# Expert outputs of a small MoE, gated on VectorE and added into DRAM by the scatter

## The chip, the cores and the metric

One core of a Trainium2 chip runs the whole kernel, in fp32. The metric is the device time in microseconds of one launch, as the median of several runs. Engine names in the views: PE is TensorE (PEld its weight loads), DVE VectorE, ACT ScalarE, POOL GpSimd, SP SyncE, which only issues DMAs here.

## The reference

Images are cut into 64 patch tokens each and joined with 77 text tokens: 16 sequences of 141 tokens, 2256 tokens of width 192. A two-directional Mamba block is added to them, and then a layer of 8 experts, of which each token uses two. What the change touches is that last layer (in shortened form):

```
xa   = layernorm(h)                                  # h: (2256, 192), the residual
s    = relu(xa @ Wr1.T + br1) @ Wr2.T + br2          # (2256, 8)
two experts with the highest s; gate = softmax over these two
out  = h + sum over the two experts e of
           gate[e] * (relu(xa @ W1[e].T + b1[e]) @ W2[e].T + b2[e])
```

## The kernel before

The program is written engine by engine, with semaphores between them. Up to about 1000 us it computes the embedding and the Mamba block; its result is `h`, in SBUF as 94 partitions x 24 x 192 (token = 94 j + p). The normalised rows go to the DRAM table `normalised` (`xr`), 2256 rows of 768 bytes behind a row of zeros.

Routing (L1235 to L1304, all on VectorE, with small products on TensorE): ranks of the scores, the position of each token in the list of its expert (lists are padded to multiples of 128), and from these two index tables, `row_from` (the row that a slot reads) and `row_to` (the row that its result goes to). A token has two results, so `expert_outputs` (`ys`) has two rows for each token, and spare rows for empty slots. SP meanwhile loads all expert weights into SBUF (`load_home`).

Then 43 tiles (`ETILES`) of 128 slots, in bodies of four (`UN`), a loop over bodies on each engine:

- POOL: `gather(t + 3)` copies a column of indices (L1392) and issues an indirect DMA that fetches 128 rows into `xg` (L1395). Then `scatter(t)` waits for the tile's output, copies its indices (L1400) and issues the indirect DMA to `ys` (L1403).
- TensorE: `turn_rows(t)` transposes the rows (L940), `second_layer(t - 1)` (L949), `first_layer(t)` (L958).
- VectorE: `copy_rows(t)` (L1339), `copy_out(t - 1)` adds b2 on the way out of PSUM (L1345), `fetch(t + 1)` reads the expert's number and copies its weights from `home` (L1333, L1335). In tiles 1 to 3 `gates(0)` to `gates(2)` compute the shares of the two experts.
- ScalarE: `relu_tile` (L611).

The order on each engine is that of the program text; no scheduler moves it. After the last scatter has landed, SP and ScalarE load both rows of every token (L387, L624, four quarters of two parts each), ScalarE multiplies the second by its share (L631), VectorE multiplies and adds the first (L1370) and adds the second (L1378), and SP stores each quarter of the output (L393). Times below call L85 what belongs to no line of its own, such as the waits at the end.

## Time and profile before

| | us |
|---|---|
| median of 3 runs | 1281.33 |
| lowest and highest | 1280.33, 1283.54 |
| the profiled execution | 1285.37 |
| its span in the profile | 1283.6 |
| TensorE busy | 1024.4 (80%) |
| VectorE busy | 1015.3 (79%) |
| ScalarE busy | 773.5 (60%) |
| POOL busy | 556.5 (43%) |

The durations below come from the profiled execution, whose times count from the start of its span. Busy time of an engine leaves out waits, semaphore instructions and the issuing of DMAs from SP; an indirect DMA on POOL is counted, as POOL itself makes its descriptors. The clock is the share of full speed (2.4 GHz) that TensorE was granted; 0.50 is 1.2 GHz. The window from 1010 us to 1032 us lies in the routing, that from 1060 us to 1235 us in the tiles, and from 1257 us on the two outputs are loaded and summed.

### The profile page before, as it was taken

The page shows a single profiled execution, that of the slowest core. Times are in us where ns is not written, and L with a number is a line of the kernel's source. Part 1 is how long each engine was busy: PE and PEld are TensorE (multiplying, and loading weights), DVE is VectorE, ACT ScalarE, POOL GpSimd, SP SyncE. Part 2 cuts the span into 40 slices and gives each one's busy share as a digit, 9 for nine tenths or more (in the row PEclk, how much of TensorE's full clock was granted, in tenths as well). Part 3 has the DMA queues.
Part 4 walks back from the last instruction along what each step waited for, and adds up shares of the span by engine and source line. Part 5 has one row for each costly group of instructions (what it writes and reads, how often), then busy time and mean ns, then how long its engine had stood idle before and what let it go on. Part 6 is the DMA issues. An engine that isn't in the chain of part 4 may idle for free.

```text
span 1283.6 us, 18395 instructions
## 1 busy us (share of the span) xinstructions
PE 1024.4 (80%) x6422; PEld 922.1 (72%) x6422; DVE 1015.3 (79%) x879; ACT 773.5 (60%) x2101; POOL 556.5 (43%) x275
## 2 busy tenths in 40 slices
PE   3867887997987888889698888856687369999990
PEld 3745776877777787777677778656677269999990
DVE  1775999899989989979998997999875655445444
ACT  0366897778689687777968868865561113333332
POOL 0002554355544445445554454553442245565640
PEclk9866989987998998899899889888799579999995
DMA  7130232222322223322232221232324411111116
GB/s 203 42 147 0 73 135 85 73 75 77 124 84 81 73 73 111 111 73 76 72 103 91 100 73 73 91 128 74 120 85 126 128 25 41 40 40 40 40 37 166
DMA packets 38733, 109.33 MB, mean 85 GB/s; under 512 B 7420, under 2 KB 25379, under 8 KB 30467
## 3 DMA queue, kind: packets, MB, share of 16 engines
q1 hardware_dynamic: 30752, 97.16, 23.1%
q0 software_dynamic: 4128, 8.46, 2.4%
q10 hardware_dynamic: 3779, 2.74, 0.9%
q8 instruction: 44, 0.72, 0.2%
q14 instruction: 30, 0.25, 0.1%
HBM read 99.29 MB, written 8.27 MB: 84 GB/s over the span
## 4 chain that ended last, share of the span: by engine, by line
PE 34%; issue 23%; DVE 19%; POOL 14%; ACT 5%; ACTq 2%; DMA 2%; SPq 0%; DVEq 0%; POOLq 0%
POOL work L1418 14%; DVE work L1107 9%; PE px L949 7%; PE px L758 6%; DVE px L1094 5%; PE pg L958 5%; PE px L958 4%; PE pg L670 3%; PE pg L705 2%; ACTq L404 2%; ACT work L500 2%; PE pg L785 1%; DMA work<-expert_outputs 1%; PE px L940 1%; PE pg L795 1%
## 5 line engine op out<-in xcount | busy, mean ns | idle before, releaser
L1418 POOL TENSOR_TENSOR work<-work 128x1974 f32<-128x1974 f32 x96 | 419.7, 4372 | 555.1 <-DVE work L1113 555.1
L758 PE MATMUL px<-work,ident 128*128 128x141 f32 x3072 | 441.5, 307 | 64.4 <-POOL work L1418 64.4
L1107 DVE TENSOR_TENSOR_SCAN work<-work,px 128x2256 f32<-128x2256 f32 x96 | 465.4, 4848 | 34.4 <-ACT work L500 28.5
L500 ACT ACTIVATE work<-acts,negA 128x140 f32<-128x140 f32 x1536 | 473.0, 399 | 17.7 <-DVE work L1107 17.4
L758 PEld LDWEIGHTS px<-work,ident 128*128 128x128 f32 x3072 | 431.2, 212 | 69.9 <-issue 69.9
L1094 DVE TENSOR_TENSOR px<-acts,work 128x2256 f32<-128x2256 f32 x96 | 241.2, 2513 | 3.1
L670 PE MATMUL pg<-xT,work 96*128 (+1 forms) x368 | 107.1, 438 | 27.3 <-ACT acts L457 13.2
L670 PEld LDWEIGHTS pg<-xT,work 96*128 96x128 f32 x368 | 72.2, 206 | 52.7 <-issue 36.5
L611 ACT ACTIVATE acts<-pg,acts 128x128 f32<-128x128 f32 x132 | 38.8, 365 | 103.5 <-PE pg L958 103.5
L949 PE MATMUL px<-acts 128*128 128x192 f32 x516 | 93.0, 330 | 0.0
L949 PEld LDWEIGHTS px<-acts 128*128 128x128 f32 x516 | 81.6, 190 | 3.2 <-ACT acts L611 0.3
L1403 POOL DMA_INDIRECT expert_outputs<-acts,xp_w x43 | 65.4, 1521 | 35.3 <-POOL xp_w L1400 35.3
L611 ACT ACTIVATE acts<-px,acts 128x128 f32<-128x128 f32 x126 | 37.0, 365 | 65.7 <-PE px L958 65.7
L1333 DVE COPY acts<-work 96x1536 f32 x43 | 41.3, 960 | 39.7 <-DVE acts L1345 38.2
L753 PE MATMUL px<-acts,diagD 128*128 128x141 f32 x192 | 45.3, 320 | 28.4 <-DVE acts L1131 28.3
L705 PE MATMUL pg<-upad,diag_conv 128*128 128x282 f32 x240 | 62.0, 411 | 6.6 <-ACT acts L443 5.7
L1345 DVE TENSOR_TENSOR acts<-px,acts 128x192 f32<-128x192 f32 x43 | 15.4, 358 | 65.2 <-PE px L949 65.1
L958 PE MATMUL pg<-acts 96*128 96x128 f32 x528 | 65.0, 282 | 0.5 <-DVE acts L1339 0.5
L958 PEld LDWEIGHTS pg<-acts 96*128 96x128 f32 x528 | 64.0, 198 | 1.2 <-DVE acts L1339 1.2
L753 PEld LDWEIGHTS px<-acts,diagD 128*128 128x128 f32 x192 | 34.3, 203 | 42.5 <-DVE acts L1131 33.4
L742 PE MATMUL pg<-out_w,acts 128*94 128x192 f32 x252 | 46.2, 340 | 22.4 <-DVE h L1140 18.0
L705 PEld LDWEIGHTS pg<-upad,diag_conv 128*128 128x128 f32 x240 | 45.3, 193 | 21.5 <-ACT acts L443 8.9
(166 smaller groups left out, 1018.3 us busy)
## 6 DMA issues: line engine op xcount, KB each, us to landing
work<-bc_rows SPq DMA_DIRECT2D x64, 1128.0 KB, 8.4
work<-in_W2b SPq DMA_DIRECT2D x8, 579.0 KB, 10.4
work<-in_W1T SPq DMA_DIRECT2D x8, 576.0 KB, 9.9
work<-in_patches SPq DMA_DIRECT2D x1, 2304.0 KB, 16.9
work<-expert_outputs SPq DMA_DIRECT2D x4, 360.0 KB
work<-expert_outputs ACTq DMA_DIRECT2D x4, 360.0 KB
out<-h SPq DMA_DIRECT2D x4, 360.0 KB
normalised<-acts SPq DMA_DIRECT2D x2, 480.0 KB
```

Source lines behind the costliest of these rows:

```text
L500: last = nc.scalar.activation(rows[:, n, t0:t1], delta[:, s, m, b * L + t0:b * L + t1], ACT.Exp, scale=negA[:, d, m, n:n + 1])
L611: last = nc.scalar.activation(mid[:, s % 2, f, :], pair[s % 2][:, bank, ST * (f - fs[0]):ST * (f - fs[0] + 1)], ACT.Relu, bias=w2[s % 2][: ...
L670: last = nc.tensor.matmul(dst[:, half, 0:HG], in_w[0:KD, d, c, 128 * m:128 * (m + 1)], xT[0:KD, c, bass.ds(g * GT + half * HG, HG)], start ...
L705: last = nc.tensor.matmul(dst[:, half, 0:HG], diag_conv[:, m, k, :], upad[:, m, 2 * half:2 * half + 2, o:o + L], start=(k == 0), stop=(k = ...
L753: nc.tensor.matmul(dst, diagD[:, d, m, :], us[:, d, m, b * L:(b + 1) * L], start=(m == 0), stop=False, skip_group_check=True)
L758: last = nc.tensor.matmul(dst, ident[:, :], X[:, k % 3, n * L:(n + 1) * L], start=False, stop=(n == NS - 1), skip_group_check=True)
L949: last = nc.tensor.matmul(px[:, 2 + s % 2, 0:D], mid[:, s % 2, f, :], w2[s % 2][:, D * f:D * (f + 1)], start=(f == 0), stop=(f == FM - 1))
L958: last = nc.tensor.matmul(pair[s % 2][:, 2 * f // FM, ST * (f % (FM // 2)):ST * (f % (FM // 2) + 1)], w1[s % 2][0:KD, c, 128 * f:128 * (f ...
L1094: nc.vector.tensor_tensor(by_state(inc), du[:, s, m, b * L:(b + 1) * L].unsqueeze(1).to_broadcast([128, NS, L]), by_state(bc[:, b % 2, 0, ...
L1107: nc.vector.tensor_tensor_scan(x, dec, add, 0.0, ALU.mult, ALU.add).then_inc(scan_d, 1)
L1403: pool.indirect_dma_start(ys, bass.IndirectOffsetOnAxis(to_now[:, s:s + 1], 0), ye[:, s], None).then_inc(ye_st[s], 16)
L1418: nc.gpsimd.tensor_tensor(x, x, bc[:, b % 2, 1, 0:CM * L], ALU.mult).then_inc(hc_pool, 1)
```

## The change

`ys` goes. A DRAM tensor `sums` (`acc`) of 2256 rows holds `h` before the tiles begin, with 128 more rows for empty slots, and the scatter of a tile adds to it (`compute_op=ALU.add`); both results of a token go to the same row. The gates are normalised before the index tables and stored beside the normalised rows, so a gathered row has 200 columns (`RW`), the last 8 of them the token's gates. VectorE copies the column of the tile's expert (`gate_now`) and multiplies the tile's output by it. Two scatters must not add to the same row at once, so each waits for the one before it. At the end one DMA copies `sums` to the output; the loads, scalings and adds of the end go.

```diff
-        xr = nc.dram_tensor("normalised", (1 + TOK, D), F32, kind="Internal").ap()
-        ys = nc.dram_tensor("expert_outputs", (ER + ETILES * ST, D), F32, kind="Internal").ap()
+        xr = nc.dram_tensor("normalised", (1 + TOK, RW), F32, kind="Internal").ap()
+        acc = nc.dram_tensor("sums", (TOK + ST, D), F32, kind="Internal").ap()
@@ SP, early
+            sp.dma_start(xr[0:1, D:RW], zeros[0:1, 0:NE]).then_inc(xa_st, 16)
+            sp.dma_start(acc[TOK:TOK + ST, :], zeros[:, :]).then_inc(acc_st, 16)
@@ SP, behind store_xa(18, NT)
+            sp.wait_ge(h_add, 4 * NG)
+            for p0, p1 in PARTS:
+                sp.dma_start(acc[0:TOK, :].rearrange("(j p) d -> p j d", p=TP)[p0:p1], h[p0:p1]).then_inc(acc_st, 16)
+            sp.wait_ge(gate_rdy, 1)
+            for p0, p1 in PARTS:
+                    sp.dma_start(xr[1:1 + TOK, D:RW].rearrange("(j p) e -> p j e", p=TP)[p0:p1], gate[p0:p1]).then_inc(xa_st, 16)
             for s in range(UN):
                 sp.wait_ge(ye_st[s], 16 * uses(s))
-            for q in range(4):
-                for p0, p1 in PARTS:
-                    sp.dma_start(yq[q][p0:p1, 0], ys[1:1 + TOK, :].rearrange("(j p) d -> p j d", p=TP)
-                                 [p0:p1, QT * q:QT * (q + 1)]).then_inc(ld_y[q][0], 16)
-            for q in range(4):
-                sp.wait_ge(moe_add, q + 1)
-                js = slice(QT * q, QT * (q + 1))
-                for p0, p1 in PARTS:
-                    sp.dma_start(out.rearrange("b t d -> (b t) d").rearrange("(j p) d -> p j d", p=TP)[p0:p1, js], h[p0:p1, js]).then_inc(stored, 16)
-            sp.wait_ge(stored, 16 * 4 * 2)
+            sp.dma_start(out.rearrange("b t d -> b (t d)"), acc[0:TOK, :].rearrange("(b t) d -> b (t d)", b=BATCH)).then_inc(stored, 16)
@@ ScalarE, at the end
-            for s in range(UN):
-                act.wait_ge(ye_st[s], 16 * uses(s))
-            for q in range(4):
-                for p0, p1 in PARTS:
-                    act.dma_start(yq[q][p0:p1, 1], ys[1 + TOK:1 + 2 * TOK, :].rearrange("(j p) d -> p j d", p=TP)
-                                  [p0:p1, QT * q:QT * (q + 1)]).then_inc(ld_y[q][1], 16)
-            act.wait_ge(share_rdy, 1)
-            for q in range(4):
-                act.wait_ge(ld_y[q][1], 16 * 2)
-                for j in range(QT):
-                    y1 = yq[q][0:TP, 1, j, :]
-                    last = nc.scalar.activation(y1, y1, ACT.Copy, scale=share[0:TP, 1, QT * q + j:QT * q + j + 1])
-                last.then_inc(scaled, 1)
@@ VectorE, routing
             then_next(nc.vector.memset(ones_j[0:TP], 1.0))
+            dve.wait_ge(r_exp, 1)
+            then_next(nc.vector.tensor_tensor(gt, gt, rk, ALU.mult))
+            then_next(nc.vector.tensor_reduce(rowsum[0:TP], gt, AX.X, ALU.add))
+            then_next(nc.vector.reciprocal(rowsum[0:TP], rowsum[0:TP]))
+            nc.vector.tensor_tensor(gt, gt, by_j(rowsum[0:TP]), ALU.mult).then_inc(gate_rdy, 1)
             dve.wait_ge(cnt_mm, 1)
...
-            then_next(nc.vector.tensor_tensor(row_to, row_to, row_from, ALU.add))
+            then_next(nc.vector.scalar_tensor_tensor(row_to, row_from, -1.0, row_to, ALU.add, ALU.add))
             then_next(nc.vector.tensor_copy(row_to_i, row_to))
-            then_next(nc.vector.tensor_scalar(row_to, row_from, float(TOK), -float(TOK), ALU.is_gt, ALU.mult))
-            then_next(nc.vector.tensor_tensor(row_from, row_from, row_to, ALU.add))
@@ VectorE, fetch
+                dve.wait_ge(ld_x[s], 16 * (i + 1))
+                nc.vector.tensor_copy(gate_now[:, s % 2:s % 2 + 1], xg[:, s, bass.ds(e + D, 1)]).then_inc(gate_cp, 1)
@@ VectorE, copy_out
-                nc.vector.tensor_tensor(ye[:, s], px[:, 2 + s % 2, 0:D], w2[s % 2][:, EW2:EW2 + D], ALU.add).then_inc(ye_cp, 1)
+                nc.vector.tensor_tensor(ye[:, s], px[:, 2 + s % 2, 0:D], w2[s % 2][:, EW2:EW2 + D], ALU.add).then_inc(ye_sum, 1)
+                dve.wait_ge(ye_sum, t + 1)
+                dve.wait_ge(gate_cp, t + 1)
+                nc.vector.tensor_scalar(ye[:, s], ye[:, s], gate_now[:, s % 2:s % 2 + 1], None, ALU.mult).then_inc(ye_cp, 1)
@@ VectorE, tiles
-                    if first and s > 0:
-                        gates(s - 1)
@@ VectorE, at the end
-            def add_first(q):
-                dve.wait_ge(ld_y[q][0], 16 * 2)
-                for j in range(QT * q, QT * (q + 1)):
-                    last = nc.vector.scalar_tensor_tensor(h[0:TP, j, :], yq[q][0:TP, 0, j - QT * q, :], share[0:TP, 0, j:j + 1],
-                                                          h[0:TP, j, :], ALU.mult, ALU.add)
-                last.then_inc(first_add, 1)
-
-            def add_second(q):
-                dve.wait_ge(first_add, q + 1)
-                dve.wait_ge(scaled, q + 1)
-                js = slice(QT * q, QT * (q + 1))
-                nc.vector.tensor_tensor(h[0:TP, js, :], h[0:TP, js, :], yq[q][0:TP, 1], ALU.add).then_inc(moe_add, 1)
@@ POOL, gather
+                need(pool, gate_cp, t - UN + 1)
+                apart(pool)
@@ POOL, scatter
-                pool.indirect_dma_start(ys, bass.IndirectOffsetOnAxis(to_now[:, s:s + 1], 0), ye[:, s], None).then_inc(ye_st[s], 16)
+                if s > 0:
+                    pool.wait_ge(ye_st[s - 1], 16 * (i + 1))
+                else:
+                    need(pool, ye_st[UN - 1], 16 * i)
+                apart(pool)
+                pool.indirect_dma_start(acc, bass.IndirectOffsetOnAxis(to_now[:, s:s + 1], 0), ye[:, s], None,
+                                        compute_op=ALU.add).then_inc(ye_st[s], 16)
@@ POOL, ahead of the first gather
-            pool.wait_ge(xa_st, 16 * 9)
+            pool.wait_ge(xa_st, 16 * 12)
             pool.wait_ge(idx_rdy, 1)
+            pool.wait_ge(acc_st, 16 * 3)
```

The program's order on POOL, second tile of a body in the loop, before. An ISA row is an instruction that only waits or counts, `xp_w` is the memory of the indices, `acts` that of `xg` and `ye`:

```order
L1392 ISA [waits xg_tr]
L1392 COPY xp_w<-xp_w 128x1
L1393 REGISTER_ALU
L1395 DMA acts<-normalised,xp_w 128x192 [waits from_cp]
L1398 REGISTER_ALU
L1400 ISA [waits ye_cp]
L1400 COPY xp_w<-xp_w 128x1
L1403 DMA expert_outputs<-acts,xp_w 10017x192 [waits to_cp]
```

The same place now:

```order
L1348 ISA [waits xg_tr,gate_cp]
L1348 COPY xp_w<-xp_w 128x1
L1349 REGISTER_ALU
L1351 DMA acts<-normalised,xp_w 128x200 [waits from_cp]
L1354 REGISTER_ALU
L1356 ISA [waits ye_cp]
L1356 COPY xp_w<-xp_w 128x1
L1360 ISA [waits to_cp]
L1364 DMA sums<-acts,xp_w 2384x192 [waits ye_st0]
```

Gather and scatter keep their order; the gather waits for `gate_cp` too, and the scatter for the landing of the scatter before it (`ye_st0`).

VectorE in the same loop, one tile, before (`px` is PSUM, `dbl` holds the numbers of the experts, `work` the weights):

```order
L1339 COPY acts<-px 96x256 [waits xg_tr]
L1345 TENSOR_TENSOR acts<-px,acts 128x192 [waits ye_st1,e_mm]
L1332 ISA [waits ye_cp]
L1332 TENSOR_LOAD dbl
L1332 ISA x2
L1333 ISA
L1333 COPY acts<-work 96x1536
L1335 ISA
L1335 COPY acts<-work 128x1350
```

and now:

```order
L1311 COPY acts<-px 96x256 [waits xg_tr]
L1317 TENSOR_TENSOR acts<-px,acts 128x192 [waits ye_st1,e_mm]
L1320 TENSOR_SCALAR acts<-acts,xp_w 128x192 [waits gate_cp,ye_sum]
L1302 ISA [waits ye_cp]
L1302 TENSOR_LOAD dbl
L1302 ISA x2
L1303 ISA
L1303 COPY acts<-work 96x1536
L1305 ISA
L1305 COPY acts<-work 128x1350
L1307 ISA [waits ld_x3]
L1307 COPY xp_w<-acts 128x1
```

The multiplication stands between the tile's output and the fetch of the next weights, and the copy of the gate (L1307), which waits for its gather, between those weights and the copy of the next turned rows.

## Rows read from the trace of the kernel before

**Rows 1.** Windows view; busy time of each engine, granted clock, DMA share, GB/s.

```profile
1010.00:1032.00 22.00, 4.17 (x48) 3.39 (x48) 21.16 (x33) 0.00 (x0) 10.07 (x3) 0.50 0.00 0
1060.00:1235.00 175.00, 175.00 (x1360) 172.51 (x1359) 87.45 (x147) 62.78 (x214) 104.30 (x144) 1.00 0.14 40
...
1257.00:1283.60 26.60, 0.00 (x0) 0.00 (x0) 13.31 (x28) 8.73 (x24) 0.00 (x0) 0.50 0.83 196
```

**Rows 2.** Groups by line, 1060 to 1235 us: count | busy, mean ns | idle before.

```profile
L1403 POOL DMA_INDIRECT expert_outputs<-acts,xp_w x36 | 56.1, 1558 | 29.6 <-POOL xp_w L1400 29.6
...
L1345 DVE TENSOR_TENSOR acts<-px,acts 128x192 f32<-128x192 f32 x36 | 12.9, 358 | 53.6 <-PE px L949 53.6
```

**Rows 3.** Timeline of POOL, one tile: start us, us, instruction, idle before.

```profile
1148.68 0.20 POOL L1392 COPY xp_w<-xp_w 128x1 uint32 x1
1149.67 0.98 POOL L1395 DMA_INDIRECT acts<-normalised,xp_w  x1 [0.79 <-POOL xp_w L1392]
1150.91 0.18 POOL L1400 COPY xp_w<-xp_w 128x1 uint32 x1 [0.25 <-DVE acts L1345]
1151.92 1.57 POOL L1403 DMA_INDIRECT expert_outputs<-acts,xp_w  x1 [0.82 <-POOL xp_w L1400]
```

**Rows 4.** Timeline of DVE and PE over the same tile.

```profile
1150.30 0.36 DVE L1345 TENSOR_TENSOR acts<-px,acts 128x192 f32<-128x192 f32 x1 [1.41 <-PE px L949]
...
1151.61 0.96 DVE L1333 COPY acts<-work 96x1536 f32 x1 [0.94 <-DVE acts L1345]
...
1152.48 0.87 DVE L1335 COPY acts<-work 128x1350 f32 x1
...
1152.78 0.38 PE L940 MATMUL px<-ident,acts 128*96 128x128 f32 x2
...
1153.28 0.41 DVE L1339 COPY acts<-px 96x256 f32<-96x256 f32 x1
...
1155.00 1.17 PE L958 MATMUL px<-acts 96*128 96x128 f32 x9
```

**Rows 5.** Timeline of POOL and DVE, last tiles but one.

```profile
1245.18 1.19 POOL L1403 DMA_INDIRECT expert_outputs<-acts,xp_w  x1 [0.84 <-POOL xp_w L1400]
1245.38 0.87 DVE L1335 COPY acts<-work 128x1350 f32 x1
```

**Rows 6.** Tile view of expert_outputs: the scatter, ns min/median/max, and landing.

```profile
L1403 POOL DMA_INDIRECT expert_outputs<-acts,xp_w x43: 985/1562/1587, 1048.8 to 1254.6; - x43
...
DMA to landing us min/median/max: 2.3/2.9/3.2
```

**Rows 7.** DMA issues of the whole run: the gather, median us to landing.

```profile
acts<-normalised,xp_w POOLq DMA_INDIRECT x43, 2.7
```

**Rows 8.** Chain that ended last, in order of time, 1250 to 1284 us.

```profile
1253.08 0.37 DVE acts L1345
...
1254.59 2.35 DMA expert_outputs<-acts,xp_w
...
1276.99 1.89 DVEq L85
```

**Rows 9.** Windows view of two stretches in which transfers set the pace.

```profile
990.00:995.00 5.00, 3.38 (x15) 2.76 (x16) 2.03 (x8) 1.48 (x3) 0.00 (x0) 0.50 1.05 305
1261.00:1264.00 3.00, 0.00 (x0) 0.00 (x0) 0.39 (x2) 0.06 (x1) 0.00 (x0) 0.50 1.14 204
```

**Rows 10.** Timeline of DVE: routing stretch and the first tiles.

```profile
1007.49 0.35 DVE L1253 COPY upad<-px 94x192 f32<-94x192 f32 x1 [0.67 <-PE px L921]
...
1032.13 0.18 DVE L1302 TENSOR_SCALAR xp_w<-xp_w 128x43 f32<-128x43 f32 x1
...
1032.59 0.18 DVE L1304 CAST xp_w<-xp_w 128x43 uint32<-128x43 f32 x1
...
1050.16 0.34 DVE L1314 TENSOR_TENSOR upad<-upad 94x192 f32<-94x192 f32 x1
```

**Rows 11.** DMA queues: packets, MB, share of 16 engines.

```profile
q10 hardware_dynamic: 3779, 2.74, 0.9%
```

More of the change, by code:

```diff
@@ L59 @@
 EW1, EW2 = 2 * FF, FM * D + FM
-ER = 1 + 2 * TOK
-QT = NT // 4
+RW = D + NE
 IDB = 64
@@ L162, in fusion_kernel @@
         piece = cutter(xp_w.rearrange("p d m x -> p (d m x)"), 2 * MD * XP)
-        share = piece(2, NT)
+        gate_now = piece(2)
         row_to, row_from = piece(ETILES), piece(ETILES)
@@ L183, in fusion_kernel @@
         piece = item_buf(DU, 1)
-        xg, ye = piece(UN, D), piece(UN, D)
-        xgT = item_buf(DELTA, 1)(2, 2, ST)
-        piece = cutter(work[:, :], 4 * 2 * QT * D)
-        yq = [piece(2, QT, D) for _ in range(4)]
+        xg = piece(UN, RW)
+        piece = item_buf(DELTA, 1)
+        xgT, ye = piece(2, 2, ST), piece(UN, D)
         px = ctx.enter_context(nc.psum_tensor("px", [128, 6, 512], F32))
@@ L232, in fusion_kernel @@
         ye_st = [sem(f"ye_st{i}") for i in range(UN)]
-        ld_y = [[sem(f"ld_y{i}{b}") for b in range(2)] for i in range(4)]
-        first_add, scaled, hot_pool = sem("first_add"), sem("scaled"), sem("hot_pool")
+        hot_pool, acc_st, gate_rdy, gate_cp, ye_sum = (
+            sem("hot_pool"), sem("acc_st"), sem("gate_rdy"), sem("gate_cp"), sem("ye_sum"))
         from_cp, to_cp = sem("from_cp"), sem("to_cp")
-        moe_add, stored = sem("moe_add"), sem("stored")
+        stored = sem("stored")
         block = ctx.enter_context(nc.Block())
@@ L1395, in gather, with scatter @@
                 pool.indirect_dma_start(xg[:, s], None, xr, bass.IndirectOffsetOnAxis(from_now[:, s:s + 1], 0)).then_inc(ld_x[s], 16)
-            def scatter(t, s):
+            def scatter(i, t, s):
                 pool.wait_ge(ye_cp, t + 1)
@@ L1407, in tiles @@
                     gather(i * UN + s + UN - 1, (s + UN - 1) % UN)
-                    scatter(i * UN + s, s)
+                    scatter(i, i * UN + s, s)
             def mult_c(it, k):
@@ L1439, in _ @@
             for s in range(REST):
-                scatter(BODIES * UN + s, s)
+                scatter(BODIES, BODIES * UN + s, s)
 def kernel(**inputs):
```

42 lines of the change are left out of this document (11 added, 31 removed).

## The prediction

> **What bounds the kernel now.** I read the windows first, because the change touches three stretches and leaves the scan (everything before 1000 us) alone. In the expert stretch TensorE is busy for all of the 175 us at the full granted clock, level 1.00, while the DMA share is 0.14 [rows 1]. The groups by line say the same from the other side: VectorE's L1345 waits 53.6 us in total, and always for TensorE [rows 2]. There are 36 scatters in those 175 us, so a tile takes 175/36 = 4.86 us, and a piece of work on another engine costs nothing as long as its own round stays below that. The tail is of another kind: from 1257 us on TensorE is idle and the DMA share is 0.83 [rows 1]. The chain that ended last runs through L1345 (ends 1253.45), the last scatter (lands 1256.94), the loads of the expert outputs and the last add (VectorE is done at 1276.99 + 1.89 = 1278.88), up to the end of the span at 1283.6 [rows 8]. The third stretch is the routing before the tiles, where VectorE works alone and no DMA moves, share 0.00 [rows 1].
>
> The engine to look at is POOL. Its round in one tile is read off [rows 3]: copy 0.20, 0.79 to the gather's issue, issue 0.98, 0.25 to the next copy, copy 0.18, 0.82 to the scatter's issue, issue 1.57, ending at 1153.49. That is 4.81 us of 4.86: nearly full, and the change adds to it. But 0.59 us of it is no work. The scatter's issue takes 985 ns at best and 1562 in the median [rows 6], and the long ones lie on VectorE's two weight copies: the copies run from 1151.61 to 1153.35 [rows 4], the issue ends 0.14 us behind them. Near the end an issue that began later, at 1245.18, took only 1.19 us, and again ended 0.12 us behind the copy (1245.38 + 0.87 = 1246.25) [rows 5]. So a POOL that falls behind by half a microsecond loses less to the copies and catches itself. Its true need is 4.81 - 0.59 = 4.22 us.
>
> **The tail (removed and added).** Removed: sixteen loads, 24 scalings on ScalarE, 24 + 4 adds on VectorE, eight stores of the output. Kept: a path from the last expert output to its landing. From 1253.45 to 1256.94 it is 3.49 us [rows 8]. Added to it: one multiplication of 128 x 192 by the gate. L1345 does as many elements from PSUM in 0.36 us [rows 4]; with the step between two dependent VectorE instructions I take 0.4. Then the adding scatter must read its destination in DRAM before it writes. No row shows that. The plain scatter lands 2.35 - 0.98 = 1.37 us behind its issue [rows 6, 8]; the gather, which does read DRAM, 2.7 - 0.98 = 1.72 us [rows 3, 7]. Bounds of the extra: 0 (the read overlaps) and 1.7 (a whole gather's landing in series). I take the middle, 0.9, so 2.3 us in all.
>
> The copy DRAM to DRAM moves 2256 x 768 bytes = 1.73 MB. Rates where transfers set the pace are 305 GB/s and 204 GB/s [rows 9]; nothing here has DRAM on both sides, so I bound it by 305 (5.7 us) and by half of 204, as if each byte counted twice (17.0 us), and take the slower measured one, being nearest to a transfer that loads both sides: 1.73/204 = 8.5 us. Around it stands what surrounds the last store now: from 1278.88 to 1283.6 are 4.7 us [rows 8], of which the last quarter of the output, 0.43 MB at 204 GB/s, is 2.1, so 2.6 us fixed. Sum: 1253.45 + 0.4 + 3.49 + 0.9 + 0.1 (SP's wait) + 8.5 + 2.6 = 1269.4, against 1283.6: **-14.2 us**.
>
> **The routing stretch.** The four operations that normalise the gates come ahead of the wait for the counts. The first of them took 0.34 us in the tiles; four with steps of 0.04 between them are 1.5, and VectorE was idle there for 0.67 us, so +0.85 [rows 10]. Two operations of the index chain go, L1302 and L1303, which filled 1032.13 to 1032.59: -0.45 [rows 10]. Together **+0.4 us**. What leaves the tiles (gates(0) to gates(2)) I put at nothing. The two stores of h (1.73 MB) and the two stores of gates (2256 pieces of 32 bytes) queue on SP behind the weight loads, which end before 1010; no DMA moves from there to 1032 [rows 1]. At 204 GB/s h is down at 1018.5. Pieces on the queue with the smallest ones take 0.009 x 16 x 1283.6 / 3779 = 0.049 us each [rows 11]; 2256/16 = 141 per engine, 6.9 us, makes 1025.4, and POOL asks at 1032.8, when L1304 is done [rows 10]. What hides them are the index operations of VectorE, with 7 us to spare; the cost is nothing.
>
> **The tiles on VectorE.** A multiplication (0.4) and a one-column copy of the gate (0.2, more than its wait and its 128 elements should need) go ahead of the copy of the turned rows (L1339). That began at 1153.28 and ended at 1153.69; TensorE takes it up at 1155.00 [rows 4]. Slack 1.3 against 0.6 added: nothing. Without the slack it would be 0.6 x 43 = 26 us. The gate copy also waits for its gather, issued at 1149.67 and landed by 1152.4; the transposes of that tile start one period after 1152.78 at 1157.6, and the gate copy comes behind them: slack over 5 us.
>
> **The tiles on POOL.** Two more waits and two more increments per tile. A wait with an increment and a register instruction has at most the 0.25 us ahead of L1400 [rows 3]; two make 0.5 at most and 0.2 as I take it, for most of that gap is VectorE's result still arriving. 4.22 + 0.2 = 4.4 (4.7 at worst), below 4.86: nothing. The gather's rows grow from 768 to 800 bytes, with as many pieces. The new wait for the scatter before holds POOL only ahead of the next scatter's issue, and behind POOL only later gathers queue. Issue end to next issue start is 3.25 us now (1148.68 to 1151.92) [rows 3], against a landing of 2.3: nothing.
>
> **Sum.** -14.2 + 0.4 = -13.8 us. The profiled execution took 1285.4 us; it is 4 us above the median of the runs, 1281.3. So the profiled one would come to 1271.6 and the median to **1267.5**. A measurement of this kernel can tell about 0.3%, 3.8 us, from no change. By the bounds of copy (5.7 to 17.0) and read (0 to 1.7) this case alone runs from 1264 to 1277.
>
> **Rivals.** *The issue gets longer.* No row shows what POOL needs to issue an adding scatter; gather and plain scatter both take 0.98 where nothing is in the way [rows 3, 6]. Half as long again, 1.47, makes POOL's round 4.42 + 0.49 = 4.9; twice as long 5.4. At 5.2 POOL lags 0.34 us a tile, 13.6 over 40 tiles, of which the gather's lead (1157.6 - 1152.4 = 5.2 us) is free until TensorE starves; the last three tiles have no gather (1.97 us each) and give most of that lead back. TensorE starves by 13.6 - 5.2 = 8.4, about +9 in all: 1276.5. For it: POOL is the fullest engine after TensorE, and VectorE's new multiplication is one more thing to get in its way. Against: the 0.59 us reserve.
> The Trainium skill ("Collectives: The Full Stack", section "The bandwidth ceiling: the fold count and why AG ≠ RS ≠ AR") says that an add in the DMA engines is slow because it needs two source reads, two read descriptors per chunk. Applied to the issue that is this rival; the plain scatter here cannot show it.
>
> *The wait becomes the chain.* Scatters now stand in single file: landing l, then 0.82 to the next issue, then 0.98 of issue. That round passes 4.86 as soon as l is over 3.06 us, eats the gain at (13.8/42 = 0.33) l = 3.4, and makes the kernel slower by more than 0.3% above 3.5. At three times the plain landing, l = 4.1, it is 5.9 us a tile: 42 x 1.04 + 1.8 (the last landing) - 13.8 = +32, 1313. For it: the read-modify-write of 128 rows is the one thing that no row here times, it repeats 43 times, and in single file nothing is given back at the end. Against: it would have to take more than twice the 1.37 us of the plain one.
>
> *The stores ahead of the tiles are late.* If 32-byte pieces take three times the mean, 141 x 0.147 = 20.7 us, they are down at 1039.2, and the first gather waits for them instead of leaving at 1032.8: -13.8 + 6.4 = -7.4, 1273.9.
>
> **Chances.** Forecast 0.58; longer issue 0.15 (0.11 still faster, 0.03 same, 0.01 slower); single file 0.22 (0.02, 0.03, 0.17); late stores 0.05. Faster 0.76, same 0.06, slower 0.18. The range starts at the forecast's low end, 1264, and goes up to 1285 so that only the slow single file and the forecast's fringe are out.
>
> **What would show it.** Right: tiles still 4.86 us apart and TensorE at 100% there; the scatter landing near 2.3 us behind its issue; POOL's L1403 successor starting 0.8 us behind its index copy; one DMA at the end of about 11.1 us from issue to the end of the span. Wrong: idle time of POOL ahead of the scatter put down to the earlier scatter's DMA, tiles over 5 us apart, TensorE idle ahead of its transposes, or a copy that takes over 17 us.

## The result, and the profile after

| | before | after |
|---|---|---|
| median of the runs (7 of each) | 1283.54 | 1278.0 |
| lowest and highest | 1280.33, 1285.03 | 1277.21, 1281.86 |
| the profiled execution's span | 1283.6 | 1280.0 |

The ratio is 0.9961, with an interval of 0.9946 to 0.9977: the change makes the kernel 0.4% faster, 5 us, where 13.8 us were forecast. 1278.0 us lies inside the range that was given, 1264 to 1285, but above the 1277 that the bounds of the forecast's own terms reach. In the profiled executions the difference splits at three moments: the first tile's transposes, VectorE's last output, and SP's first DMA of the end.

| us | before | after | difference |
|---|---|---|---|
| start to the first transposes | 1038.65 | 1038.43 | -0.2 |
| the tiles: first transposes to VectorE's last output | 214.79 | 225.72 | **+10.9** |
| last output to SP's first DMA | 3.63 | 8.38 | +4.75 |
| from there to the end of the span | 26.53 | 7.47 | -19.1 |

The end gives what it was meant to, and the tiles take most of it back. Windows view of after, with the columns of [rows 1]:

```profile
1010.00:1032.00 22.00, 4.16 (x48) 3.39 (x48) 21.16 (x33) 0.00 (x0) 10.07 (x3) 0.50 0.20 48
1060.00:1235.00 175.00, 169.84 (x1300) 165.68 (x1299) 97.96 (x205) 60.29 (x205) 117.58 (x134) 1.00 0.26 38
```

TensorE was busy for all 175 us before [rows 1]; now it idles for 5.2, and its weight loads, which come first, wait longer still. The groups by line of the same 175 us of after say for what (count | busy us, mean ns | idle before):

```profile
L1364 POOL DMA_INDIRECT sums<-acts,xp_w x34 | 67.7, 1990 | 32.2 <-POOL xp_w L1356 30.2 <-DVE xp_w L1307 2.0
...
L1351 POOL DMA_INDIRECT acts<-normalised,xp_w x33 | 34.9, 1059 | 26.2 <-POOL xp_w L1348 25.4 <-DVE acts L1320 0.8
...
L1348 POOL COPY xp_w<-xp_w 128x1 uint32 (+1 forms) x34 | 28.3, 832 | 0.0
...
L926 PE MATMUL px<-ident,acts 128*96 128x128 f32 x68 | 13.7, 283 | 5.2 <-DMA acts<-normalised,xp_w 5.0
...
L1320 DVE TENSOR_SCALAR acts<-acts,xp_w 128x192 f32<-128x192 f32 x34 | 11.9, 351 | 1.2
L1356 POOL COPY xp_w<-xp_w 128x1 uint32 (+1 forms) x33 | 8.2, 248 | 0.0
L926 PEld LDWEIGHTS px<-ident,acts 128*96 128x96 f32 x68 | 6.7, 126 | 7.8 <-DMA acts<-normalised,xp_w 7.8
```

The scatter's index copy, which waits for the tile's output, had this line before:

```profile
L1400 POOL COPY xp_w<-xp_w 128x1 uint32 (+1 forms) x36 | 6.6, 183 | 12.8 <-DVE acts L1345 12.8
```

TensorE's transposes (L926) wait for the gather. 34 scatters fit where 36 did: a tile takes 175/34 = 5.15 us, not 4.86. The gather itself lands as fast as it did, 2.7 us after its issue in the median in both kernels ([rows 7], and the DMA issues of after below), so it is issued late. Before, POOL stood 12.8 us ahead of L1400 until VectorE had the tile's output, 0.36 us a tile; now it waits 0.0 at the same place (L1356), so POOL is the engine that is never free. Its scatter's record is 1990 ns in the mean, against 1558 [rows 2], and the gather's index copy (L1348), 0.20 us before [rows 3], takes 832 ns. In the first tile the scatter began 1.3 us behind VectorE's output, from the 13th on some 6.6: that is how far POOL fell behind before TensorE began to wait for it. The timeline shows the scatter and that index copy, POOL first and then VectorE's copies of the weights in the same tiles of after (start us, us):

```profile
1148.86 2.37 POOL L1364 DMA_INDIRECT sums<-acts,xp_w  x1 [0.91 <-POOL xp_w L1356]
1150.67 0.77 POOL L1348 COPY xp_w<-xp_w 128x1 uint32 x1
1152.23 1.01 POOL L1351 DMA_INDIRECT acts<-normalised,xp_w  x1 [0.80 <-POOL xp_w L1348]
1153.24 0.20 POOL L1356 COPY xp_w<-xp_w 128x1 uint32 x1
1154.42 1.61 POOL L1364 DMA_INDIRECT sums<-acts,xp_w  x1 [0.98 <-POOL xp_w L1356]
1155.46 0.78 POOL L1348 COPY xp_w<-xp_w 128x1 uint32 x1
```

```profile
1148.77 0.96 DVE L1303 COPY acts<-work 96x1536 f32 x1 [0.95 <-DVE acts L1320]
1149.64 0.87 DVE L1305 COPY acts<-work 128x1350 f32 x1
...
1153.57 0.96 DVE L1303 COPY acts<-work 96x1536 f32 x1 [0.96 <-DVE acts L1320]
1154.44 0.88 DVE L1305 COPY acts<-work 128x1350 f32 x1
```

Read the scatter by when POOL's next instruction starts, since its record overlaps that. The second one began 0.85 us into VectorE's first copy, and POOL went on 1155.46 - 1154.42 = 1.04 us later. The first began 0.09 us into a copy, and POOL went on after 1.81: it stood until that copy ended at 1149.73, and then needed 0.94. And in both cases the index copy behind an adding scatter takes 0.77, where 0.20 stood behind a plain one. POOL's own work in a tile, steps between its instructions included, is now 1.04 + 0.77 + 0.79 + 1.01 + 0.20 + 0.95 = 4.76 us of TensorE's 4.86, so only 0.1 us is left for being held.

The end of after, from the chain of waits, and SP's copy from the timeline:

```profile
1254.24 5.10 DMA sums<-acts,xp_w
...
1260.14 3.60 DMA sums<-acts,xp_w
...
1264.51 3.53 DMA sums<-acts,xp_w
```

```profile
1268.81 1.57 POOL L1364 DMA_INDIRECT sums<-acts,xp_w  x1 [2.53 <-DMA sums<-acts,xp_w]
1272.53 0.62 SPq L392 DMA_DIRECT2D out<-sums  x1
```

The last scatters stand in single file, 4.3 us apart; the last output was there at 1264.15 and its scatter began at 1268.81. The copy itself is short. DMA issues of after, in KB each and us to landing, then the landing of all 43 scatters (source view of L1364):

```profile
out<-sums SPq DMA_DIRECT2D x1, 1692.0 KB, 7.0
...
acts<-normalised,xp_w POOLq DMA_INDIRECT x43, 2.7
```

```profile
DMA to landing us min/median/max: 3.5/4.0/5.1
```

An adding scatter lands 1.2 us later than a plain one at best (3.5 against 2.3, [rows 6]). The DMA view of a stretch that holds the transfers of one scatter, before (1153 to 1155.2 us) and after (1150 to 1153.2 us):

```profile
DMA packets 48, 0.10 MB, mean 45 GB/s; under 512 B 16, under 2 KB 32, under 8 KB 48
```

```profile
DMA packets 144, 0.10 MB, mean 31 GB/s; under 512 B 16, under 2 KB 144, under 8 KB 144
```

For the same bytes there are three times the packets: 128 of one row each (768 bytes), where the plain scatter had 32 for its 128 rows.

### The profile page after: what moved, and what is told of

Read it like the earlier page. It is cut to its first block, busy times and chain, and to the rows that moved or that the text cites. A ratio compares the mean times of both kernels' runs of the same rounds, so it can differ in the third digit from the quotient of the medians.

```text
span 1280.0 us, 18601 instructions
## 1 busy us (share of the span) xinstructions
PE 1026.3 (80%) x6422; PEld 921.0 (72%) x6422; DVE 1018.1 (80%) x929; ACT 765.2 (60%) x2077; POOL 581.5 (45%) x275
## 3 DMA queue, kind: packets, MB, share of 16 engines
q10 hardware_dynamic: 1403, 1.01, 0.3%
## 4 chain that ended last, share of the span: by engine, by line
issue 31%; POOL 21%; DVE 20%; PE 18%; ACT 5%; ACTq 2%; DMA 1%; POOLq 1%; DVEq 0%
POOL work L1380 14%; DVE work L1093 9%; PE px L744 6%; DVE px L1080 5%; PE pg L656 3%; POOL xp_w L1348 3%; POOL acts L1351 2%; PE pg L691 2%; ACTq L403 2%; ACT work L499 2%; PE pg L771 1%; DMA sums<-acts,xp_w 1%; POOL xp_w L1356 1%; POOL sums L1364 1%; PE pg L781 1%
## 5 line engine op out<-in xcount | busy, mean ns | idle before, releaser
L1364 POOL DMA_INDIRECT sums<-acts,xp_w x43 | 83.7, 1947 | 46.0 <-POOL xp_w L1356 35.8
L610 ACT ACTIVATE acts<-pg,acts 128x128 f32<-128x128 f32 x132 | 38.9, 365 | 105.8 <-PE pg L944 105.8
L610 ACT ACTIVATE acts<-px,acts 128x128 f32<-128x128 f32 x126 | 37.1, 365 | 73.9 <-PE px L944 73.9
L1351 POOL DMA_INDIRECT acts<-normalised,xp_w x43 | 46.3, 1077 | 35.1 <-POOL xp_w L1348 32.7
```

Of the source, the lines that this page charges most:

```text
L610: last = nc.scalar.activation(mid[:, s % 2, f, :], pair[s % 2][:, bank, ST * (f - fs[0]):ST * (f - fs[0] + 1)], ACT.Relu, bias=w2[s % 2][: ...
L1364: pool.indirect_dma_start(acc, bass.IndirectOffsetOnAxis(to_now[:, s:s + 1], 0), ye[:, s], None, compute_op=ALU.add).then_inc(ye_st[s], 16)
```

## Experiments

All ratios are to the kernel before, which ran on the same chip. Stage is the second row of the table above, "to SP" the third, both from the one profiled execution. The first transposes lie between 1033.2 and 1040.2 us in these profiles, although the scan ahead of them is the same, so the stages tell the kernels apart better than the medians do. The edits are to the changed kernel.

| run | median us | ratio, interval | stage | to SP |
|---|---|---|---|---|
| the changed kernel | 1278.0 | 0.9961, 0.9946-0.9977 | 225.7 | 8.4 |
| plain_in_file | 1263.9 | 0.9837, 0.9812-0.9862 | 214.9 | 3.7 |
| add_own_rows | 1271.4 | 0.9906, 0.9889-0.9922 | 218.4 | 4.8 |
| plain_own_rows | 1264.6 | 0.9849, 0.9832-0.9865 | 214.5 | 3.6 |
| no_multiply | 1268.8 | 0.9879, 0.9863-0.9896 | 214.4 | 5.9 |
| psum_twice | 1271.1 | 0.9898, 0.9857-0.9938 | 215.1 | 7.6 |
| gate_on_act | 1271.8 | 0.9914, 0.9879-0.9949 | 227.8 | 7.1 |
| w2_on_act | 1269.5 | 0.9893, 0.9855-0.9930 | 215.1 | 5.4 |
| idx_on_dve | 1267.1 | 0.9866, 0.9835-0.9897 | 214.6 | 5.5 |
| mul_after_copies | 1287.1 | 1.0026, 1.0005-1.0047 | 234.1 | 8.9 |
| mul_after_idx | 1269.1 | 0.9881, 0.9856-0.9906 | 215.6 | 5.9 |
| idx_gate | 1266.2 | 0.9860, 0.9835-0.9885 | 214.3 | 5.7 |
| both | 1265.6 | 0.9864, 0.9839-0.9889 | 214.9 | 5.7 |
| plain_pad_copy | 1265.2 | 0.9849, 0.9820-0.9879 | 214.7 | 3.7 |
| plain_pad_add | 1272.7 | 0.9916, 0.9896-0.9936 | 223.6 | 3.8 |
| w_on_act | 1287.8 | 1.0044, 1.0018-1.0071 | 235.7 | 4.8 |

### The addition, the wait and the multiplication, one at a time

**plain_in_file** leaves the addition out, so that a later row overwrites an earlier one:

```diff
-                pool.indirect_dma_start(acc, ..., ye[:, s], None, compute_op=ALU.add).then_inc(ye_st[s], 16)
+                pool.indirect_dma_start(acc, ..., ye[:, s], None).then_inc(ye_st[s], 16)
```

> The changed kernel with compute_op taken off the scatter: it writes instead of adding (so the residual and the first of a token's two results are overwritten), and still waits for the scatter before it. Theory A (an adding scatter costs POOL more to issue, and POOL's round of 5.15 us a tile sets the pace): the scatter's issue falls from 1.9 back to about 1.56 us, tiles are 4.86 to 4.9 us apart, TensorE is 100% busy in them, the scatter lands 2.9 us after it starts, and the whole is 13 to 15 us faster than the changed kernel (about 1264). Rival B (the waits in single file and their instructions on POOL make the round long): tiles stay above 5.1 us, gain under 4 us.

**add_own_rows** keeps the addition and drops the wait; so that no two scatters meet, each result gets a row of its own, which leaves out the sum over the experts; the index tables are again those of before.

```diff
-                if s > 0:
-                    pool.wait_ge(ye_st[s - 1], 16 * (i + 1))
-                else:
-                    need(pool, ye_st[UN - 1], 16 * i)
-                apart(pool)
...
-        acc = nc.dram_tensor("sums", (TOK + ST, D), F32, kind="Internal").ap()
+        acc = nc.dram_tensor("sums", (1 + 2 * TOK + ETILES * ST, D), F32, kind="Internal").ap()
```

> The scatter still adds, but every slot has a row of its own (a larger tensor, index tables as before the change), so the wait for the scatter before it is taken out (the sums of a token's two results are left out, only the first 2256 rows are copied out). Theory A: tiles stay at 5.1 us or more and TensorE keeps starving; only the end gets shorter, since the last three scatters no longer wait 2.5 to 3.1 us each: 3 to 4 us faster than the changed kernel (about 1274.5). Rival B: tiles go back to 4.9 us, 13 us or more faster.

**plain_own_rows** has both edits.

> Both at once: plain scatter, own rows, no wait between scatters (sums left out). What stays of the change are the gates on VectorE, the stores ahead of the tiles and the one copy at the end. Theory A: nearly the time of the plain scatter in single file, at most 1 us less, 1263. Rival B: much of the gain comes only here. Rival C (VectorE's multiplication and gate copy crowd POOL): tiles stay above 5 us even here.

**no_multiply** leaves out the weighting by the gates:

```diff
-ALU.add).then_inc(ye_sum, 1)
-                dve.wait_ge(ye_sum, t + 1)
-                dve.wait_ge(gate_cp, t + 1)
-                nc.vector.tensor_scalar(ye[:, s], ye[:, s], gate_now[:, s % 2:s % 2 + 1], None, ALU.mult).then_inc(ye_cp, 1)
+ALU.add).then_inc(ye_cp, 1)
```

> The changed kernel without VectorE's multiplication by the gate (left out; the gate column is still copied). Theory A: POOL's issue and round stay within 0.1 us of 1.9 and 5.15; 0.5 to 2 us faster, 1277. Rival C: tiles back to 4.9 us, 10 us faster.

Leaving out the addition gives most: the kernel takes 1263.9 us, 14.1 less (1.2% by the ratios), and the tiles are back at 214.9. Groups by line of plain_in_file, 1060 to 1235 us:

```profile
L1364 POOL DMA_INDIRECT sums<-acts,xp_w x36 | 51.8, 1440 | 34.4 <-POOL xp_w L1356 34.4
...
L926 PE MATMUL px<-ident,acts 128*96 128x128 f32 x72 | 13.8, 273 | 0.0
...
L1348 POOL COPY xp_w<-xp_w 128x1 uint32 x36 | 7.3, 202 | 0.0
```

36 scatters again, the index copy back at 202 ns, and no idle time ahead of the transposes. The wait costs little by itself: between the two plain kernels it makes no difference. With the addition its removal takes 7.3 of 10.9 us out of the tiles, which lies between what I expected (nothing) and its rival (all of it), since it is 0.13 us a tile on an engine without reserve (28.5 us of idle time ahead of 35 scatters, 0.81 each, where after has 32.2 ahead of 34, 0.95). Without the multiplication the tiles are at pace as well, against my expectation of 0.5 to 2 us. So three different small reliefs each repair the same thing, in whole or for the most part, which says that POOL is just past its limit, not which of the three is to blame.

### Is it the multiplication's own hold on POOL, or the delay it makes?

Two theories were left: that the multiplication, from SBUF to SBUF, holds POOL itself, or that it only shifts the scatter against VectorE's copies. **psum_twice** does the sum from PSUM a second time in the place of the multiplication (the weighting is left out, the delay stays). **gate_on_act** multiplies on ScalarE, nothing left out. **w2_on_act** copies the second layer's weights on ScalarE, nothing left out. **idx_on_dve** copies both index columns on VectorE, a tile ahead for the gather, so that POOL only issues DMAs; nothing left out.

```diff
# psum_twice
-                nc.vector.tensor_scalar(ye[:, s], ye[:, s], gate_now[:, s % 2:s % 2 + 1], None, ALU.mult).then_inc(ye_cp, 1)
+                nc.vector.tensor_tensor(ye[:, s], px[:, 2 + s % 2, 0:D], w2[s % 2][:, EW2:EW2 + D], ALU.add).then_inc(ye_cp, 1)
# gate_on_act, ahead of relu_tile(t), for t - 1
+                nc.scalar.activation(ye[:, s], ye[:, s], ACT.Copy, scale=gate_now[:, s % 2:s % 2 + 1]).then_inc(ye_cp, 1)
# w2_on_act, behind relu_tile(t), for t + 1
+                nc.scalar.activation(w2[s % 2], home[:, bass.ds(e, 1), EW1:]..., ACT.Copy).then_inc(w2_rdy, 1)
# idx_on_dve: in fetch, and in copy_out
+                    nc.vector.tensor_copy(from_now[:, s:s + 1], row_from_i[:, bass.ds(t + UN, 1)]).then_inc(from_cp, 1)
+                nc.vector.tensor_copy(to_now[:, s:s + 1], row_to_i[:, bass.ds(t, 1)]).then_inc(to_cp, 1)
```

> The multiplication by the gate is replaced by the sum out of PSUM done a second time (the gating is left out): the tile's output is ready as late as with the multiplication, but VectorE reads PSUM and not SBUF alone. Theory L (the multiplication itself, an operation from SBUF to SBUF, stops POOL for its 0.33 us): behaves like the kernel without it, tiles from first transpose to last output 214 to 216 us, ratio to the kernel before 0.987 to 0.989. Theory P (what hurts is that output and weight copies come 0.4 us later against POOL's work): stays at 223 to 227 us, ratio 0.995 to 0.997.

> ScalarE does the multiplication by the gate; all else as in the changed kernel, nothing left out. The output is ready some 0.6 us later than without gating. Theory L: 214 to 216 us of tiles, the end as without the multiplication (5.9 us from the last output to the copy's issue, 7.5 to the end), ratio 0.987 to 0.99. Theory P: 223 us or more.

> ScalarE copies the second weights (128 x 1350), VectorE only the first; nothing left out. Of the 1.83 us a tile in which VectorE copies from SBUF to SBUF 0.87 go. If POOL's round is long because its scatter's issue is held up by these copies, the issue falls from 1.99 to 1.6 us, the round to 4.86, the tiles to 215 us, 10 us less than the changed kernel. If the round is POOL's own work alone, nothing changes. ScalarE's own load (0.9 for the register, 1.4 for the copy, 2.2 for relu, of 4.86) should just fit; if not, TensorE waits for it and it is slower.

> VectorE copies the two index columns a tile, POOL only issues DMAs; nothing left out. POOL's round loses two copies and the steps to and from them, over 1 us of 5.15, so it falls far below 4.86: tiles 215 us, the last three scatters wait only for one another (5 to 6 us from the last output to the copy's issue), 12 us less than the changed kernel, ratio 0.987. If instead VectorE's two more copies come in TensorE's way, tiles stay above 218 us.

Both theories fell. gate_on_act has no multiplication on VectorE and its profiled tiles took 227.8 us; psum_twice has the whole delay and 215.1. gate_on_act's ten runs lie from 1265.4 to 1283.9 us: one program, and by these times at pace in some executions and not in others (the one profiled took 1283.7). What these kernels differ in is where POOL's instructions begin against VectorE's copies. An issue that began in the first copy let POOL go on 0.90 to 0.97 us behind the end of that copy: in after 1.81 us from its start when it began 0.09 in, 1.38 at 0.52, 1.04 at 0.85; in no_multiply 1.33 at 0.56. In after the two copies stand back to back, so this could as well be 0.14 us behind the end of both. w2_on_act, whose second copy is on ScalarE, decides it: POOL goes on 1.34 us after the start, 0.91 behind the end of the first copy, with no second one there. Its timeline, POOL and VectorE:

```profile
1142.95 0.96 DVE L1319 COPY acts<-work 96x1536 f32 x1 [0.97 <-DVE acts L1335]
1143.48 1.91 POOL L1379 DMA_INDIRECT sums<-acts,xp_w  x1 [0.91 <-POOL xp_w L1371]
...
1144.82 0.77 POOL L1363 COPY xp_w<-xp_w 128x1 uint32 x1
```

One at 0.94 in after, just inside the second copy, took 1.70. So there is a window, some 0.6 to 0.93 us into the first copy, in which POOL keeps up, and no_multiply and w2_on_act have nearly all of their scatters there or just ahead (0.52 to 0.87). psum_twice keeps up at another place: from 1085 us on its scatters begin clear of both copies (1.03 to 1.05 us each), nearly 4 us behind their output, and what the copies hold is the gather's issue, by less:

```profile
1141.52 0.96 DVE L1303 COPY acts<-work 96x1536 f32 x1 [0.97 <-DVE acts L1320]
1142.09 1.30 POOL L1351 DMA_INDIRECT acts<-normalised,xp_w  x1 [0.79 <-POOL xp_w L1348]
```

Why each kernel ends at its place was not tried. In after 12 of the 34 scatters from 1060 to 1235 us began 0.07 to 0.16 us into the first copy, where the hold is longest; that VectorE's copies follow POOL there, once TensorE waits for gathers, fits, but is not shown.

idx_on_dve takes both index copies out of POOL's round, and beats the kernel before and the changed one: 1267.1 us. It also tries the single file. Groups by line, 1060 to 1235 us:

```profile
L1367 POOL DMA_INDIRECT sums<-acts,xp_w x36 | 75.0, 2084 | 54.7 <-DMA sums<-acts,xp_w 51.5 <-DVE xp_w L1310 3.1
...
L926 PE MATMUL px<-ident,acts 128*96 128x128 f32 x72 | 13.8, 273 | 0.0
```

Each scatter now waits 1.4 us for the one before it, 36 still fit, and TensorE waits for nothing: the single file by itself is inside 4.86 us. The scatters add here as in the changed kernel, with the same packets and landings (4.1 us in the median), so it is not their transfers that delay the tiles.

### Moving the scatter behind the copies

If only holds in the scatter's issue mattered, the scatter should go behind the copies. **mul_after_copies** moves the multiplication there; **mul_after_idx** adds idx_on_dve to it; **idx_gate** is idx_on_dve with gate_on_act, **both** is idx_on_dve with w2_on_act. Nothing is left out in any of them.

```diff
-                dve.wait_ge(ye_sum, t + 1)
-                dve.wait_ge(gate_cp, t + 1)
-                nc.vector.tensor_scalar(ye[:, s], ...).then_inc(ye_cp, 1)
...
                 nc.vector.tensor_copy(w2[s % 2], ...).then_inc(w_rdy, 1)
+                if not isinstance(t, int) or t > 1:
+                    multiply(t - 2, (s - 2) % UN)
```

> The changed kernel with nothing left out; only the place of the multiplication moves, from ahead of VectorE's two weight copies to behind them. The scatter's issue waits for the multiplication, so it now begins behind both copies. Theory (an issue that begins while VectorE runs a weight copy is held until that copy ends and then needs 0.91 us; nothing else makes POOL's round too long): the issues take 1.0 to 1.1 us whatever the phase, POOL's round needs 4.76 us of 4.86, the tiles stay at TensorE's pace: from the first tile's transposes to the last output 214.5 to 216 us (225.7 in the changed kernel), ratio to the kernel before 0.986 to 0.990. Rival A (each multiplication and its semaphores on VectorE cost the same wherever they stand): 222 us or more, ratio above 0.994. Rival B (the adding scatter itself is too long for the period, the phase only adds noise): POOL's round stays above 5.0 us, ratio above 0.994. As the output is ready for the scatter some 1.8 us later, the end can get no shorter than in the changed kernel, except that scatters which aren't late don't queue there: 5 to 8 us from last output to the copy's issue.

> As the run before, and both index copies of POOL on VectorE, so that POOL only issues DMAs. Theory: POOL has some 2 us of reserve in each tile; stage 214.5 to 215.5, the last scatters less in single file; ratio 0.984 to 0.988. Against the index copies on VectorE alone (0.9866) the difference should be at most 0.002, since the tiles already ran at TensorE's pace there. Rival (VectorE becomes the full engine: multiplication, gate and two index columns behind the copies delay the turned rows): TensorE waits for VectorE, stage over 218.

> Both index copies on VectorE and the multiplication by the gate on ScalarE. The kernel with the multiplication on ScalarE alone spread over 1265 to 1284 us, in either mode of POOL. Theory (that spread is POOL at the edge of its round): with the index copies gone from POOL its 10 runs stay together, within 4 us, at 1264 to 1268; stage 214.5 to 215.5; ratio 0.984 to 0.988. Rival (the spread comes from ScalarE's place in the chain, not from POOL): the spread stays above 10 us.

> Both index copies on VectorE, and the copy of the second layer's weights on ScalarE. Theory: TensorE already sets the pace with the index copies moved, so the second step gives nothing: stage 214.5 to 215.5, ratio 0.985 to 0.988 (0.9866 with the index copies alone). Rival (VectorE's copies still cost the scatters something that shows in the time): ratio 0.983 or less.

My expectation of mul_after_copies was wrong: it is slower than the kernel before. Its timeline, POOL and VectorE:

```profile
1151.18 1.01 POOL L1359 DMA_INDIRECT acts<-normalised,xp_w  x1 [0.80 <-POOL xp_w L1356]
1152.19 1.03 POOL L1364 COPY xp_w<-xp_w 128x1 uint32 x1
1152.21 0.97 DVE L1303 COPY acts<-work 96x1536 f32 x1 [0.95 <-DVE acts L1321]
...
1157.55 1.03 DVE L1303 COPY acts<-work 96x1536 f32 x1 [0.95 <-DVE acts L1321]
1157.80 1.59 POOL L1364 COPY xp_w<-xp_w 128x1 uint32 x1
1158.50 0.84 DVE L1305 COPY acts<-work 128x1350 f32 x1
```

The scatter's index copy, 0.20 us when free, ends at 1153.22, 0.04 behind VectorE's copy, and at 1159.39, 0.05 behind the second one. The hold is not the scatter's alone: it hits the index copies and the gather's issue as well. POOL works 4.76 us of 4.86 and the copies take 1.8 of them, so a shift only chooses which instruction is hit. With the index copies gone from POOL the same order runs near TensorE's pace (mul_after_idx, 215.6). idx_gate stays within 1264.1 to 1269.2 us over its 4 runs, 5 us where 4 were expected, and gate_on_act spread over 18 us in ten. Once POOL has its reserve, nothing further is seen: both, idx_gate and idx_on_dve are within each other's intervals.

### Is POOL's time enough, and are the copies what holds it?

**plain_pad_copy** and **plain_pad_add** leave the addition out and put filler on POOL behind each scatter; **w_on_act** copies both weights on ScalarE, nothing left out.

```diff
# plain_pad_copy
+                nc.gpsimd.tensor_copy(zeros[:, 0:96], zeros[:, 96:192])
# plain_pad_add
+                nc.gpsimd.tensor_tensor(zeros[:, :], zeros[:, :], zeros[:, :], ALU.add)
# w_on_act: in ScalarE's loop, and not on VectorE
+                nc.scalar.activation(w1[s % 2]..., home[0:KD, bass.ds(e, 1), 0:EW1]..., ACT.Copy).then_inc(w_rdy, 1)
+                nc.scalar.activation(w2[s % 2], home[:, bass.ds(e, 1), EW1:]..., ACT.Copy).then_inc(w2_rdy, 1)
```

> The scatter no longer adds (the residual and the first of a token's two results are overwritten, so the sum is left out), and a small copy of zeros on POOL (128 x 96) follows each scatter's issue, of perhaps 0.2 to 0.3 us. POOL-time theory: the adding scatter costs the tiles only through the 0.57 us that it keeps POOL longer; what the added read does in DRAM and on the queue costs them nothing. The plain scatter's round is 4.2 us at least; with this copy some 4.5: stage 214.5 to 216 us, ratio 0.983 to 0.987. Rival (the addition slows the gathers through DRAM or the queue): the same here, as nothing adds, so this run only gives the first point of the scale.

> As the run before (the sum left out), but the filler behind each scatter's issue is an addition of zeros on POOL (128 x 192), of perhaps 0.5 to 0.6 us, as long as what the adding scatter keeps POOL beyond the plain one. POOL-time theory: the round comes to 4.7 to 4.9 us before holds, and the tiles fall out of TensorE's pace as in the changed kernel: stage 218 to 228, ratio 0.989 to 0.999, although no scatter adds anything. Rival (it is the transfer: the doubled packets and the read in DRAM delay the gathers' landing): stage stays at 214.5 to 216, ratio 0.983 to 0.987, whatever POOL does, as long as the filler is under 0.6 us.

> The changed kernel with nothing left out, both copies of a tile's weights on ScalarE instead of VectorE. Hold theory (what lengthens POOL's round beyond the 4.76 us of its own work is VectorE's copies from SBUF to SBUF, in whichever of POOL's instructions they fall): every scatter's issue is followed by POOL's next instruction after 1.03 to 1.05 us, no index copy lasts over 0.8 us, the scatters' record has no median above 1.65 us, and gathers are never late. Unless ScalarE sets the pace: its work is then 3.1 + 1.5 = 4.6 us of 4.86 per tile; if it fits, stage 214.5 to 216, ratio 0.986 to 0.990, and if not, TensorE waits for ScalarE, not for a gather. Rival (POOL is held by any engine's traffic in SBUF, or by its own work alone): issues above 1.1 us remain, and TensorE waits for gathers, stage above 220.

Groups by line of plain_pad_add, 1060 to 1235 us:

```profile
L1364 POOL DMA_INDIRECT sums<-acts,xp_w x34 | 44.8, 1317 | 32.3 <-POOL xp_w L1356 30.4 <-DVE xp_w L1307 1.9
...
L1305 DVE COPY acts<-work 128x1350 f32 x35 | 33.4, 955 | 0.0
...
L1365 POOL TENSOR_TENSOR zeros<-zeros 128x192 f32<-128x192 f32 x34 | 19.1, 562 | 0.6
...
L926 PE MATMUL px<-ident,acts 128*96 128x128 f32 x70 | 14.2, 284 | 3.0 <-DMA acts<-normalised,xp_w 2.7
```

Nothing is added in DRAM here, and yet 0.56 us of filler on POOL brings back 34 scatters, TensorE's wait for the gathers, and 8.7 of the 10.8 us by which the adding scatter lengthens the tiles (223.6 against 214.9 and 225.7). A filler of 0.28 us (plain_pad_copy) costs nothing. So it is POOL's time, with a threshold between the two. The filler isn't a perfect stand-in: unlike the adding scatter it also holds VectorE, whose second copy takes 955 ns, where it takes 870 in after and in plain_in_file. Of the remaining 2.1 us, 0.9 is a single gap in after that plain_pad_add does not have, ahead of one gather's issue, 1.69 us for 0.79; its cause stays open. The rest may be the issue's own 0.06.

```profile
1247.31 1.02 POOL L1351 DMA_INDIRECT acts<-normalised,xp_w  x1 [1.69 <-issue]
```

w_on_act, tile view of sums (ns min/median/max), and groups by line:

```profile
L1379 POOL DMA_INDIRECT sums<-acts,xp_w x43: 1571/1604/1645, 1045.5 to 1271.5; - x43
```

```profile
L962 PE MATMUL pg<-acts 96*128 96x128 f32 x408 | 49.6, 278 | 3.9 <-ACT acts L610 3.9
...
L962 PE MATMUL px<-acts 96*128 96x128 f32 x384 | 46.7, 278 | 4.6 <-ACT acts L610 4.6
...
L1363 POOL COPY xp_w<-xp_w 128x1 uint32 x32 | 24.6, 769 | 0.0
```

With the copies on ScalarE no scatter is held in 43 (1645 ns at most, where after has 2401), and the index copy behind it takes 0.77 us: the holds are VectorE's, the 0.77 is the adding scatter's. The kernel is slower for it (1.0044), because TensorE now waits for ScalarE's copies (L610); that was the expectation's proviso, and it came true.

## Why the forecast missed

- **The step that failed is "The tiles on POOL: nothing".** It took POOL's true need as 4.22 + 0.2 = 4.4 us, 4.7 at worst; it is 4.76 before any hold. The adding scatter keeps POOL 0.63 us longer (0.06 in the issue, 0.57 in the copy behind it), and the issue had been given no extra at all. The new wait costs 0.13 us, inside the 0.2. That the round is no longer than 4.76 (4.22 + 0.63 + 0.13 would be 5.0) is because the 4.22 also held 0.25 us in which POOL only waited for VectorE's output, and which is no work. Of the reserve that was to absorb the rest, "a POOL that falls behind by half a microsecond loses less to the copies and catches itself" held only in a window. The hold ends with the copy that the issue began in, and not 0.14 us behind both copies: in [rows 3, 4] the first copy ended at 1152.57, and 0.92 us later is 1153.49, so that the second copy's end lay there by chance. Past 0.93 us a late issue falls into the second copy and loses more, and index copies and the gather's issue are held too. Measured cost: +10.9 us in the tiles for a forecast of 0, of which the multiplication behind the last output is 0.4.
- **The rival "The issue gets longer" is what happened**, in mechanism, at 0.15. It put the round between 4.9 and 5.4 us and at 5.2 gave 1276.5; the round is 5.15 and the time 1278.0. The time came close partly by luck: the rival took the tiles as +9 and the tail as the forecast had it, whose two errors cancel (below). The row that would have raised its chance was in view: POOL's round of 4.81 of 4.86. Its place was slightly different: most of the extra shows as the time of the next instruction. Holds came on top of the longer issue, which the rival did not have. The range to 1285 held the result because it had been stretched for the rivals; the forecast's own terms end at 1277.
- **The source of that rival.** The Trainium skill ("Collectives: The Full Stack", section "The bandwidth ceiling: the fold count and why AG ≠ RS ≠ AR") says that an add in the DMA engines needs two source reads. What the trace shows is 144 packets for 48 at the same bytes, one for each row; it shows no second read, nor whether the packets are what keeps POOL.
- **The tail** was forecast at -14.2 and is -19.1 + 4.75 + 0.36 (the multiplication) = -14.0, but by two errors that cancel. The copy and what follows it were over-sized: 8.5 + 2.6 = 11.1 us from its issue to the end of the span, measured 7.5. It landed 7.0 us behind its issue, 1.73 MB at 247 GB/s, between the two bounds, and 0.5 us were left behind it. The way from the last output to SP was under-sized: 3.49 + 0.9 + 0.1 = 4.5 us, measured 8.4. The landing of 0.9 extra is 1.2 (add_own_rows, 4.8 us in all); the single file adds to it where the tiles are at pace (5.4 to 5.9 in idx_on_dve, w2_on_act, no_multiply), and a late POOL the rest (psum_twice, whose POOL is late as well, takes 7.6). The prediction let the single file cost nothing at the end.
- **The multiplication** 0.4: 0.32 to 0.35 and a step of 0.04. Right. **VectorE's slack** hid it and the gate's copy: in these stretches TensorE waited for gathers, not for VectorE.
- **The routing**, +0.4: the first transposes come 0.2 us earlier, which is within the 7 us by which they differ from profile to profile. The stores ahead of the tiles are hidden; the DMA share in 1010 to 1032 us is 0.20, where it was 0.00, and no gather waited for them.
- **The wait becomes the chain**: no. It needed a landing of over 3.06 us behind the issue; 4.0 - 1.04 = 3.0 is close below, and idx_on_dve shows scatters that wait on each other all the time and still keep the pace.

The rule that bears on the failed step is in the Trainium skill ("SBUF — State Buffer", section "Who interferes with whom"): a VectorE copy from SBUF to SBUF can take the port pair that it shares with GpSimd, and the other engine then blocks fully, for the whole instruction. The trace agrees: holds that end with a copy, on issues and index copies alike, and none once the copies are on ScalarE. That the port is the cause in these rows is the page's account; what the runs show is that VectorE's copies cause the holds.

## What to carry to other kernels

An engine whose own work fills 98% of the period (4.76 of 4.86 us) is a bound already: add up its round without holds and without its waits, and count as reserve only what is left when its instructions fall in the worst place against the engine that holds it. An accumulating indirect DMA costs the issuing engine as well as the queue, here 0.6 us a tile, and the cure was to take small copies off that engine (idx_on_dve, 1267.1 us, or with the gate on ScalarE 1266.2), not to shift its work. Where the executions of one program spread as gate_on_act's do, an engine at the edge of its round is a thing to look for; with POOL's reserve restored (idx_gate) the spread was 5 us in 4 runs.

## What the runs showed of the hardware

- An adding indirect DMA of 128 rows of 768 bytes: POOL goes on 1.04 us after its start (0.98 for a plain one), the small copy behind it takes 0.77 us for 0.20, it lands after 3.5 us at best and 4.0 in the median (2.3 and 2.9 before), and makes 144 packets, one for each row and 16 small ones, where the plain one makes 48.
- VectorE's copies of 96 x 1536 and 128 x 1350 fp32 hold POOL's small copies until they end (0.02 to 0.07 us behind), and a descriptor-making issue until 0.90 to 0.97 us behind the end of one. In mul_after_copies a few issues that began in the first copy were held to the end of the second (begun 0.59 in, POOL went on 2.04 us later = 1.13 + 0.91). What decides between the two was not tried.
- A copy from DRAM to DRAM of 1.73 MB in one DMA landed after 7.0 us, 247 GB/s.
